# Moving the first product with values behind the query projection in an attention loop

### Which function is being tuned?

```python
q = jnp.einsum('bsd,ed->bse', x, Wq).reshape(bsz, seqlen, HQ, D)   # HQ 32, D 128
k = jnp.einsum('bsd,ed->bse', x, Wk).reshape(bsz, seqlen, HK, D)   # HK 8
v = jnp.einsum('bsd,ed->bse', x, Wv).reshape(bsz, seqlen, HK, D)
q = _rope(_rmsnorm(q, q_norm_w), pos)
k = _rope(_rmsnorm(k, k_norm_w), pos)
...
scores = jnp.einsum('bqhd,bkhd->bhqk', q, k_all) * SCALE
scores = jnp.where(valid[:, None, None, :], scores, -1e+30)
probs = jax.nn.softmax(scores, axis=-1)
o = jnp.einsum('bhqk,bkhd->bqhd', probs, v_all)
o = o.reshape(bsz, seqlen, HQ * D)
return jnp.einsum('bse,de->bsd', o, Wo)
```

### What was edited?

In TensorE's list of a turn, `times_values(0)` moves from ahead of score row 3 to behind the query projection. All that it reads and writes stays the same, as do the lists of the other engines.

```diff
                     score(2)
                 if ends:
                     turn_probs(n - 1, q, 2)
-                    times_values(0)
                 if works:
                     score(3)
                 if begins:
                     project_q()
                 if ends:
+                    times_values(0)
                     turn_probs(n - 1, q, 3)
                     times_values(1)
                     turn_probs(n - 1, q, 4)
```

### What does the profiler show before the change?

The page is one execution under the profiler, slowest core; times in us unless marked ns, Lnnn a source line. Parts: engine busy times, 40 slices in busy tenths (PEclk is TensorE's granted clock), DMA queues, the critical chain, the costliest instruction groups (busy, mean ns, idle before and its releaser), DMA issues. The chain is left out here.

```text
span 1327.7 us, 31091 instructions
## 1 busy us (share of the span) xinstructions
PE 1238.0 (93%) x6992; PEld 1042.9 (79%) x6992; DVE 989.0 (74%) x2202; ACT 782.4 (59%) x1624; POOL 923.2 (70%) x1289
## 2 busy tenths in 40 slices
PE   2199789999999999999999999999999999999978
PEld 0178678888888888888888888888888888888757
DVE  7557477787778777877787778777877787778733
ACT  3133456666666666666666666666666666666544
POOL 5775377777777777777777777777777777777511
PEclk9999899999999999999999999999999999999999
DMA  4031323333333232333333333323333333332035
GB/s 172 22 103 54 81 71 84 81 82 80 82 81 81 70 77 75 82 81 82 81 82 80 82 81 81 75 72 78 80 82 80 82 81 82 80 82 55 0 129 197
DMA packets 235048, 108.99 MB, mean 82 GB/s; under 512 B 152593, under 2 KB 218386, under 8 KB 234770
## 3 DMA queue, kind: packets, MB, share of 16 engines
q1 hardware_dynamic: 235026, 108.73, 32.0%
HBM read 106.55 MB, written 35.65 MB: 107 GB/s over the span
## 5 line engine op out<-in xcount | busy, mean ns | idle before, releaser
L341 ACT ACTIVATE prob<-scores,bias,q_inv 128x640 f32<-128x640 f32 x256 | 226.7, 886 | 319.7 <-DVE bias L436 319.7
L410 DVE TENSOR_TENSOR ptL<-turned,ptH 128x512 fp32r<-128x512 f32 x320 | 217.0, 687 | 91.5 <-ACT ptH L334 88.6
L258 POOL TENSOR_SCALAR prob<-prob,den_inv 128x640 f32<-128x640 f32 x256 | 231.9, 906 | 39.8 <-DVE den_inv L441 39.8
L430 DVE CUSTOM_DVE_ANT_0 scores<-scores,late 128x640 f32<-128x640 f32 x256 | 211.8, 828 | 53.5 <-PE scores L60 44.6
L536 PE MATMUL turned<-ident,prob 128*128 128x128 f32 x1280 | 195.8, 276 | 0.3 <-DVE ptL L410 0.2
L536 PEld LDWEIGHTS turned<-ident,prob 128*128 128x128 f32 x1280 | 155.0, 141 | 40.5 <-issue 21.7
L334 ACT CAST ptH<-turned 128x512 fp32r<-128x512 f32 x320 | 176.2, 583 | 15.7 <-PE turned L536 15.7
L60 PE MATMUL p_q<-wH,xH 128*128 (+1 forms) x512 | 178.6, 349 | 2.8 <-DVE xL L410 2.3
L60 PE MATMUL p_q<-wH,xL 128*128 (+1 forms) x512 | 173.7, 339 | 0.0
L60 PE MATMUL p_q<-wL,xH 128*128 (+1 forms) x512 | 173.7, 339 | 0.0
L60 PE MATMUL scores<-kH,qH 128*128 128x320 f32 x512 | 165.0, 322 | 4.5 <-ACT prob L341 2.0
(11 more groups left out here) (213 smaller groups left out, 2906.1 us busy)
## 6 DMA issues: line engine op xcount, KB each, us to landing
gathered<-in_kv_cache SPq DMA_DIRECT2D x1024, 32.0 KB, 2.1
wr<-in_wall SPq DMA_DIRECT2D x71, 320.0 KB, 3.1
k_raw<-gathered SPq DMA_DIRECT2D x64, 256.0 KB, 3.6
v_raw<-gathered SPq DMA_DIRECT2D x64, 256.0 KB, 3.9
raw_mask<-in_mask SPq DMA_DIRECT2D x8, 1024.0 KB, 5.5
acc<-in_x SPq DMA_DIRECT2D x1, 2048.0 KB, 10.5
xTs<-in_xT SPq DMA_DIRECT2D x1, 2048.0 KB, 14.9
out<-y SPq DMA_DIRECT2D x8, 256.0 KB, 2.2
```

The source lines that it names most:

```text
L258: done = Gp.tensor_scalar(prob[p][:, h, :], prob[p][:, h, :], den_inv[p][:, h:h + 1], 1.0, ALU.mult, ALU.mult)
L341: A.activation(prob[p][:, h, :].rearrange("p (a k) -> p a k", a=2), scores[h % 2][:, :, 0:HALF], ACT.Exp, bias=bias[p][:, h:h + 1], scale= ...
L410: return V.tensor_tensor(o, full, high.bitcast(FP32), ALU.subtract)
L430: V.tensor_tensor_reduce(out=s, in0=s, in1=late[:, :, :], scale=1.0, scalar=LOWEST, op0=ALU.subtract, op1=ALU.max, accum_out=row_max[:, h: ...
```

### How fast was the old version?

| | before |
|---|---|
| median of 3 runs | 1326.93 us (1326.3 to 1327.28) |
| the profiled execution's own time | 1329.55 us |
| its span | 1327.7 us |
| TensorE matmul busy | 1238.0 us, 93% |
| VectorE busy | 989.0 us, 74% |
| GpSimd busy | 923.2 us, 70% |
| ScalarE busy | 782.4 us, 59% |
| mean granted TensorE clock | 0.992 |

### What happened to the run time?

Run time went down by 1.7%.

The kernel after took 1304.49 us (median of 4 runs, 1303.77 to 1305.26), the kernel before beside it 1327.11 us (1326.3 to 1327.9): a ratio of 0.983, 95% interval 0.9814 to 0.9845, or 22.6 us less. The change was faster, by more than twice the 8.6 us of the forecast, and outside its range.

A forecast was written before the change was run, and what follows sets the result against it. TensorE was taken to bound the loop, with gaps from the query projection's chain. 10.0 us saved per 1000 us made 10.8 us over some 1080 us, less a fifth 8.6 us: 1318.3 us, range 1313 to 1326.

The forecast's parts named there:

- What bounds the loop, and the chain from the projection through q_w, GpSimd's addition, the turning of the queries and the split to the next scores: TensorE bounds 64 turns of about 17.3 us, but near a turn's end waits for the chain starting at its query projection.
- the 13.7 us in 1000 us that the prediction counted: TensorE's wait at the turning of the queries, in 1000 us of the kernel before.
- The product's consumers lose nothing: The moved product's consumers are late: the fourth turning of probabilities keeps its place, so ScalarE and VectorE get it unchanged.
- The way to the other side, a wait of score row 3 for the exponential of row 1: Without the product as cover TensorE waits at score row 3: 0.3 us a turn gives 1346 us; slower 0.09.
- In the other parity nothing is won there: In every second turn q_w followed VectorE's own work without a wait, so the earlier projection wins nothing there.
- The 0.33 us passes through the whole chain: VectorE's 0.33 us wait, saved every second turn, reaches the next scores and the normalised probabilities: 10.0 us per 1000 us.
- A fifth off for chains that come up behind: Deduction from the summed gain for other chains becoming limiting: 10.8 us cut to 8.6 us, 0.65%.

### Why was the prediction wrong?

The measured time was 1304.5 us, below the range of 1313 to 1326. The main cause of the gain beyond the forecast, and of about half of all of it: in this loop VectorE and GpSimd stop each other where a VectorE instruction with two inputs in SBUF meets a GpSimd instruction, and the one that comes second waits. The earlier projection shifted who comes first. With the projection left where it was and only VectorE's two splits of the keys exchanged, so that GpSimd's last row came first, the kernel took 1314.8 us in place of 1328.0: 13.1 us out of a gain of 22.6. The other half is the earlier projection itself, about 12 us where the splits were exchanged already. By the mean turn the two steps are 17.32 to 17.10 us and 17.10 to 16.91.

- **What bounds the loop, and the chain from the projection through q_w, GpSimd's addition, the turning of the queries and the split to the next scores:** right, but not the whole. In the kernel after both waits of that chain are gone, and with the first product moved behind score row 3 but not behind the projection the time was 1328.9 us against 1328.0. But TensorE had two more waits near the end of a turn, each longer than the 13.7 us in 1000 us that the prediction counted: 20.7 us for GpSimd's last normalised row and 18.9 us for the low part of the probabilities from VectorE. Of the 0.41 us by which the mean turn got shorter, 0.21 were ahead of the product that needs this low part.
- **The product's consumers lose nothing:** right as far as the traces show. Product and score row 3 together take 1.66 us of TensorE in both orders, and no wait for the moved product is in the list of the kernel after.
- **The way to the other side, a wait of score row 3 for the exponential of row 1:** it didn't come. The exponential's sum was read by 705.95 us, the row started at 706.09, right behind the turning ahead of it.
- **"In the other parity nothing is won there":** this failed. It took the alternation as given. The turn without a wait was the long one, 17.61 us against 17.02, and VectorE was late in it because the bias of score row 2 took 0.62 us in place of 0.16 behind a GpSimd row. The trace of the kernel before showed this: 719.04 + 0.80 and 719.23 + 0.62 end together. It showed too that TensorE waited for the queries in all 58 turns of 1000 us, and not only in the 30 in which VectorE had waited for the projection. When the splits were exchanged and the bias no longer stalled, VectorE waited for the projection in all 59 turns of 1000 us, 22.7 us in place of 10.0. The wait was worth taking away in every turn.
- **"The 0.33 us passes through the whole chain", to the normalised rows too:** it passed and grew. GpSimd's last row was taken at the length that it had, 1.24 us. It had that length because it began 0.10 us behind VectorE's split of the cached keys. Begun 0.16 us ahead of the split it takes 0.80 us, and the split takes 1.15, which costs nothing, because its result was wanted only with that of the queries. The idle time of TensorE's weight loading ahead of the row, 20.7 us in 1000, vanished; its matmuls gained 0.09 us a turn there. With that row held back behind the split in the kernel after, the time went to 1325.0 us.
- **"A fifth off for chains that come up behind":** wrong in sign, nothing that came up behind cost time, and the shorter GpSimd row brought a second gain. Ahead of every second turn TensorE's sequencer branches back in the loop (0.21 us). While GpSimd's last row was long, the turning of it was late, the branch came on top, and the first scores started 0.70 us behind that turning in place of 0.48. GpSimd's next work didn't wait for that, so its first row started 0.18 us ahead of the bias of score row 2 (8.48 us behind the first scores, the bias at 8.66) and stalled it. With the last row short the branch is hidden, the first scores start 0.55 us behind the turning in every turn, GpSimd's first row comes at 8.66 or 8.74 us, and the bias is free. This link is read from the traces; no run changed the branch alone. But the stall stood in all 29 turns with the branch in the kernel before and, with GpSimd's last row held back, in all 29 again and in one other, and in none of the kernel after or with only the splits exchanged. The attempt to free that bias with a hold on GpSimd freed it and stalled the next one, and gained 4.5 us.
- **Its size:** 8.6 us forecast, 22.6 measured. The earlier projection by itself, on top of exchanged splits, was worth 0.94%, about 12 us, near the 10.8 us that the sum had before its deduction.

By TensorE's own starts the exchanged splits shortened a turn by 0.215 us: 0.12 at the product that had waited for VectorE behind the stalled bias, 0.09 ahead of the turning of the normalised rows, 0.04 ahead of the first scores, less 0.03 at the turning of the queries. What the freed bias alone would bring stays open, as no run freed it and left the rest.

The Trainium skill, page "SBUF — State Buffer", section "Who interferes with whom", says that a VectorE instruction with two SBUF inputs contends with a GpSimd instruction that reads SBUF, that issue order decides which of them blocks, and that a VectorE instruction with at most one SBUF input, outside the 2-port modes, does not contend. This case's traces agree: the split of the cached keys (two SBUF inputs) takes 0.68 us first and 1.15 to 1.24 second, GpSimd's row 0.80 first and 1.24 second, while a ptL split with one input in PSUM takes its usual 0.69 us at 711.95 beside GpSimd's addition of 1.30 us at 712.06, and 0.69 us also as the second, at 697.58 in the kernel before, beside a GpSimd subtraction of 1.30 us at 697.42.

### What carries over to other kernels?

Where one instruction has two lengths in one loop, or turns of a loop alternate, look for what ends at the same moment on the other engine before costing a change by those lengths: a length measured beside a neighbour belongs to the order as much as to the instruction. When VectorE and GpSimd meet over SBUF, let the one on the critical path come first; exchanging two independent lines of VectorE was worth 1% here. A wait that shows in half of the turns may be hidden in the other half by a stall: with the stall removed, the wait for the projection went from 10.0 us in 30 turns to 22.7 us in 59. Where every second turn differs, see how many turns one body of the loop holds and where the branch falls.

### What did the runs show of the hardware?

- Behind a GpSimd instruction a VectorE instruction on one column (128x1) took 0.62 us in place of 0.16 and ended within 0.01 us of it. In five of the traces there are 411 such pairs that start at least 0.08 us apart with 0.2 us or more of the first left, with the bias (128x1), the cached keys' split (128x512) or GpSimd's row (128x640) as the second. In all of them the stall was 0.12 to 0.16 us shorter than what was left of the first when the second started: 0.61 left gave 0.46 for the bias, 0.62 left 0.47 for the split, 0.58 left 0.45 for the row. The size of the stalled instruction made no difference beyond that. In 60 more pairs of bias and row the starts lie within 0.02 us of each other, and there the bias isn't stalled (at most 0.03 us longer).
- The blocking goes both ways and the start order decided: starts 0.10 us apart gave 0.68 and 1.25 us in one order, 0.16 us apart 1.19 and 0.80 in the other.
- The loop ran in a pattern of two turns, 17.61 and 17.02 us, with one stall of 0.45 us in every second turn. Its body holds two turns, and the stall stood in the turn that opens with the sequencer's branch (0.21 us), where this branch wasn't hidden behind a wait. In the three kernels in which it was hidden the two kinds of turn differ by at most 0.09 us.
